# Attention tokens prepared chunk by chunk, and the causal mask of the maximum's blocks moved from TensorE to VectorE

## Chip, cores and metric

One core of a Trainium2 chip runs the whole kernel. The metric is the device time of one execution in microseconds (us). TensorE, VectorE, ScalarE, GpSimd and SyncE run side by side and are ordered by semaphores that the kernel names itself; on each engine the instructions run in the order in which they are written.

## The reference

A tower of two layers over 2048 tokens with 64 features: an embedding lookup, a mamba block, a tree of 255 nodes (`L0_ffn`), causal attention with 8 heads (`L1_attn`) and a mixture of 16 experts. The change lies in the attention and at the seam of the tree and the attention:

```python
h = h + _L0_ffn_ref(_layernorm(h, axis=-1), ...)
h = h + _L1_attn_ref(_layernorm(h, axis=-1), ...)

def _L1_attn_ref(x, Wq, bq, Wk, bk, Wv, bv, Wu, bu):
    q = (x @ Wq + bq).reshape(b, t, h, e)
    k = (x @ Wk + bk).reshape(b, t, h, e)
    v = (x @ Wv + bv).reshape(b, t, h, e)
    scores = jnp.einsum('bihe,bjhe->bhij', q, k) / jnp.sqrt(jnp.asarray(e, jnp.float32))
    scores = jnp.where(j >= i, -jnp.inf, scores)
    scores = jnp.where(i == 0, 0.0, scores)
    att = jax.nn.softmax(scores, axis=-1)
    att = jnp.where(i == 0, 0.0, att)
    out = jnp.einsum('bhij,bjhe->bihe', att, v).reshape(b, t, h * e)
    return out @ Wu + bu
```

## The kernel before

**Tiling.** The 2048 tokens are 16 tiles of 128 (`NT`), or 4 chunks of 512 (`NCH`, one PSUM bank each, `TPC` = 4 tiles). PSUM has eight banks, `ps[:, 0]` to `ps[:, 7]`. Numbers are kept in two parts, a high part rounded to `fp32r` and a low part (what the rounding left), so `vx` holds for each token its normalised features' high part and its low part side by side; transposed, they become `k1` and `k2`.

**The seam.** The tree leaves its results in DRAM (`slots_y`). GpSimd gathers them with 16 indirect DMAs (L708), one a tile, each half counted by a semaphore `s_res`. VectorE zeroes pads (L1798 to L1804), takes the low part of the query weights (L1808) and then handles two halves of eight tiles: add the gathered result to `h1` (L1812), `layernorm` (L1447 to L1462, eight instructions in a chain, each waiting for the one before; in its midst ScalarE takes the square root, L1202, in `ln_std`). After both halves it adds the bias `bub` to `h3` (L1817). GpSimd splits each half into `vx` (L735, L737). TensorE turns the 16 tiles (L999) into banks 0 to 3. ScalarE copies each chunk into `k1` and `k2` (L1353, L1354), VectorE into the lower half of `k1` (L1874). After all of it ScalarE loads the table of Exp, and the queries of the four chunks of head 0 are made (`prep` L1013, L1014 on TensorE; `queries_hi` L1361 on ScalarE, `queries_lo` L1825 on VectorE, `queries` L718 on GpSimd).

**The stream.** A unit is one head and one chunk of 512 queries (32 units). Unit (h, ic) has 4(ic + 1) steps, one for each tile of 128 keys: 40 steps a head, 320 in all. In a step `scores_turned` makes scores (two matmuls, L1052 and L1053, and a `mask_k` matmul, L1056, in the diagonal tiles), ScalarE takes the exponential twice (L1372, L1373), GpSimd forms the low part (L728), and `LAG_V` = 4 steps later `values` multiplies both parts with `vx` (L1071, L1073). The exponentials' tiles `phi`, `pt` and `plo` form a ring of `RING` = 6.

Ahead of a unit its row maxima are needed: `scores_max` makes 4(ic + 1) blocks of scores (L1026) in banks 0 to 2 in turn, and where the block holds the diagonal a second matmul (L1029) adds the mask `mask_q`, the identity times -1e30 above the diagonal. VectorE's `take_max` reduces each block (L1834), then the row (L1838), and splits it into two parts (L1840, L1842); `turn_max` (L1037) turns it with the identity `nident_r`, and `max_row` (L1848) puts it into `q2`, where the scores' second matmul subtracts it. At the end of a unit `project` (L1083) and `add_head` (L1854 to L1864) add its part of the output to `h3`.

**The order** is written out by hand. The dictionaries `max_at`, `turn_at`, `proj_at` and `prep_at` say in which step which block, turn, projection or query product is issued; every engine's loop reads them. For a unit of head 1 to 7, `turn_max` stands two steps after its last block; for head 0 one step.

## Time and profile before

| | us |
|---|---|
| median of three runs | 1016.67 |
| lowest, highest | 1012.29, 1018.91 |
| profiled execution | 1018.24 |
| its span in the profile | 1016.5 |

| engine | busy us | share of the span | instructions |
|---|---|---|---|
| TensorE, matmul (PE) | 794.8 | 78% | 3959 |
| TensorE, weight load (PEld) | 553.5 | 54% | 3960 |
| VectorE (DVE) | 676.0 | 67% | 1251 |
| ScalarE (ACT) | 594.8 | 59% | 1163 |
| GpSimd (POOL) | 635.0 | 62% | 586 |

The seam lies between 370 and 421 us, the attention stream between 421 and about 875 us. Busy time of matmuls is modelled: they are pipelined, and neighbours overlap in it. A share over the whole span mixes stages, so the stretches below are read one by one.

### The profile page before, as it was taken

The page shows a single profiled execution, that of the slowest core. Times are in us where ns is not written, and L with a number is a line of the kernel's source. Part 1 is how long each engine was busy: PE and PEld are TensorE (multiplying, and loading weights), DVE is VectorE, ACT ScalarE, POOL GpSimd, SP SyncE. Part 2 cuts the span into 40 slices and gives each one's busy share as a digit, 9 for nine tenths or more (in the row PEclk, how much of TensorE's full clock was granted, in tenths as well). Part 3 has the DMA queues.
Part 4 walks back from the last instruction along what each step waited for, and adds up shares of the span by engine and source line. Part 5 has one row for each costly group of instructions (what it writes and reads, how often), then busy time and mean ns, then how long its engine had stood idle before and what let it go on. Part 6 is the DMA issues. An engine that isn't in the chain of part 4 may idle for free.

```text
span 1016.5 us, 13228 instructions
## 1 busy us (share of the span) xinstructions
PE 794.8 (78%) x3959; PEld 553.5 (54%) x3960; DVE 676.0 (67%) x1251; ACT 594.8 (59%) x1163; POOL 635.0 (62%) x586
## 2 busy tenths in 40 slices
PE   1648888851559990799999999999999999349993
PEld 1212222231559980476767777677777676245662
DVE  5368999968736645576667676666666762557776
ACT  3446666642424422467776777777767678238882
POOL 7105666610766616278888888989888889405662
PEclk9978999976659975699999999999999999659996
DMA  3600000057010000000000000000000000000000
GB/s 26 138 0 1 0 1 1 1 74 117 19 56 17 15 16 16 1 1 1 1 2 1 1 1 2 1 1 1 1 1 2 0 2 1 0 0 1 1 1 21
DMA packets 32154, 13.74 MB, mean 14 GB/s; under 512 B 27154, under 2 KB 30359, under 8 KB 32090
## 3 DMA queue, kind: packets, MB, share of 16 engines
q1 hardware_dynamic: 30554, 11.29, 5.9%
q0 software_dynamic: 1536, 1.67, 1.3%
q8 instruction: 30, 0.49, 0.2%
q14 instruction: 34, 0.28, 0.1%
HBM read 9.52 MB, written 3.44 MB: 13 GB/s over the span
## 4 chain that ended last, share of the span: by engine, by line
PE 55%; POOL 15%; DVE 15%; ACT 7%; issue 5%; DMA 2%; POOLq 0%; SPq 0%; ACTq 0%; DVEq 0%
POOL arena L652 7%; PE ps L1026 7%; PE ps L1052 6%; PE ps L1071 5%; PE ps L955 5%; PE ps L1053 5%; PE ps L1073 5%; ACT late L1275 3%; PE ps L1162 3%; PE ps L1148 3%; PE ps L936 2%; PE ps L1083 2%; POOL plo L728 2%; POOL slots_x L682 2%; DVE mx L1834 1%
## 5 line engine op out<-in xcount | busy, mean ns | idle before, releaser
L728 POOL TENSOR_TENSOR plo<-arena,phi 128x512 fp32r<-128x512 f32 (+1 forms) x320 | 361.8, 1130 | 68.7 <-ACT arena L1373 32.9
L1834 DVE TENSOR_REDUCE mx<-ps 128x1 f32<-128x512 f32 (+2 forms) x320 | 189.0, 608 | 104.0 <-PE ps L1026 57.5
L1372 ACT ACTIVATE phi<-ps 128x512 fp32r<-128x512 f32 (+1 forms) x320 | 173.1, 541 | 124.8 <-PE ps L1053 76.0
L1373 ACT ACTIVATE arena<-ps 128x512 f32<-128x512 f32 (+1 forms) x320 | 172.2, 538 | 0.0
L652 POOL TENSOR_TENSOR arena<-arena,late 128x512 f32<-128x512 f32 x64 | 81.1, 1268 | 97.8 <-DVE arena L1588 66.2
L1052 PE MATMUL ps<-qk 128*128 128x512 f32 (+1 forms) x320 | 126.4, 395 | 1.9 <-DVE qk L1848 1.9
L1071 PE MATMUL ps<-phi,vx 128*128 128x512 f32 (+1 forms) x320 | 125.4, 392 | 0.0
L1026 PE MATMUL ps<-qk 128*128 128x512 f32 (+2 forms) x320 | 122.2, 397 | 1.4 <-DVE qk L1825 1.4
L1073 PE MATMUL ps<-plo,vx 128*128 128x512 f32 (+1 forms) x320 | 118.3, 370 | 2.7 <-POOL plo L728 2.5
L1053 PE MATMUL ps<-qk 128*128 128x512 f32 (+1 forms) x320 | 117.3, 367 | 0.0
L854 PE MATMUL ps<-arena,ident 128*128 128x512 f32 x128 | 72.3, 647 | 21.7 <-POOL arena L652 21.6
L1588 DVE TENSOR_TENSOR_SCAN arena<-ps,arena 128x512 f32<-128x512 f32 x64 | 80.6, 1261 | 0.0
L1073 PEld LDWEIGHTS ps<-plo,vx 128*128 128x128 f32 x320 | 60.8, 190 | 15.8 <-POOL plo L728 7.7
L767 POOL TENSOR_TENSOR qk<-arena,qk 128x512 fp32r<-128x512 f32 x32 | 41.3, 1290 | 44.0 <-ACT qk L1411 42.7
L1052 PEld LDWEIGHTS ps<-qk 128*128 128x128 f32 x320 | 61.8, 193 | 11.8 <-DVE qk L1848 2.3
L1026 PEld LDWEIGHTS ps<-qk 128*128 128x128 f32 x320 | 61.8, 195 | 11.8 <-issue 3.8
L1071 PEld LDWEIGHTS ps<-phi,vx 128*128 128x128 f32 x320 | 62.0, 194 | 8.4
L1053 PEld LDWEIGHTS ps<-qk 128*128 128x128 f32 x320 | 61.0, 190 | 7.6
L1275 ACT ACTIVATE late<-ps 128x512 f32<-128x512 f32 x64 | 38.2, 597 | 43.1 <-POOL arena L652 42.4
L695 POOL TENSOR_TENSOR arena<-arena 128x768 f32 (+1 forms) x32 | 46.4, 1473 | 25.5 <-PE ps L936 21.3
L1162 PE MATMUL ps<-qk 128*128 128x512 f32 x128 | 51.5, 489 | 0.7 <-POOL qk L767 0.7
L1424 ACT ACTIVATE arena<-ps,b1T 128x512 f32<-128x512 f32 x64 | 44.0, 690 | 11.7 <-PE ps L1148 11.7
(354 smaller groups left out, 1561.1 us busy)
## 6 DMA issues: line engine op xcount, KB each, us to landing
w2a_raw<-in_L_ffn_w2s SPq DMA_DIRECT2D x7, 512.0 KB, 9.2
w<-in_L_ffn_w SPq DMA_DIRECT2D x3, 512.0 KB
slots_x<-arena SPq DMA_DIRECT2D x4, 304.0 KB, 3.1
arena<-slots_x SPq DMA_DIRECT2D x1, 912.0 KB, 4.6
w2a_raw<-in_L_ffn_w2s SPq DMA_DIRECT2D x2, 256.0 KB, 6.5
slots_y<-sq SPq DMA_DIRECT2D x4, 128.0 KB, 2.3
slots_y<-xn SPq DMA_DIRECT2D x4, 128.0 KB, 2.4
out_h<-xn SPq DMA_DIRECT2D x1, 512.0 KB, 3.8
```

What stands on the lines that cost most here:

```text
L652: pool.tensor_tensor(hc[:, g % 4, :], hs[:, g % DS, :], c_sb[:, g % 2, :], ALU.mult).then_inc(s_hc, 1)
L728: pool.tensor_tensor(plo[:, g % RING, lo:BANK], pt[:, g % RING, lo:BANK], phi[:, g % RING, lo:BANK].bitcast(F32), ALU.subtract).then_inc(s ...
L1026: m = pe.matmul(ps[:, g % 3, 0:w], q1[:, h % 2, q0:q0 + P], k1[:, jc * BANK:jc * BANK + w], start=True, stop=jc < ic)
L1052: pe.matmul(ps[:, bank, lo:BANK], k1[:, k * P:(k + 1) * P], q1[:, h % 2, qs], start=True, stop=False)
L1053: m = pe.matmul(ps[:, bank, lo:BANK], k2[:, k * P:(k + 1) * P], q2[:, h % 2, qs], start=False, stop=k < 4 * ic)
L1071: pe.matmul(ps[:, bank, lo:BANK], vx[:, k, :], phi[:, g % RING, lo:BANK], start=(k == 0), stop=False)
L1073: pe.matmul(ps[:, bank, lo:BANK], vx[:, k, :], plo[:, g % RING, lo:BANK], start=False, stop=last)\
L1162: m = pe.matmul(ps[:, 4 + c % 2, :], w2p[:, w, :, :].rearrange("p k e -> p (k e)"), hp[:, k, w % HR, :], start=False, stop=(w == NE - 1 an ...
L1372: act.activation(phi[:, g % RING, lo:BANK], ps[:, 3 + g % 2, lo:BANK], ACT.Exp)
L1373: act.activation(pt[:, g % RING, lo:BANK], ps[:, 3 + g % 2, lo:BANK], ACT.Exp).then_inc(s_ex, 1)
L1588: dve.tensor_tensor_scan(hs[:, k, :], ps[:, 4 + g % 2, :], dbu[:, g % 2, :], hs[:, k, BANK - 1:BANK] if c else 0.0, ALU.mult, ALU.add).the ...
L1834: dve.tensor_reduce(mx[:, n % 2, r, jc:jc + 1], ps[:, g % 3, 0:w], AX_X, ALU.max).then_inc(s_mxd, 1)
```

## The change

1. **Chunks in place of halves.** The gathers are counted by chunk of four tiles. VectorE's `tokens(c)` adds, normalises, adds the bias into `h3` and takes the low part of `vx` for one chunk; ScalarE's `values_hi(c)` takes the square root and the high part. GpSimd no longer splits `vx`. TensorE's `turn_keys(c, bank)` turns one chunk, ScalarE's `keys(c, bank)` makes all three copies (VectorE's copy into `k1` goes to ScalarE).
2. **Earlier unit 0.** The order on each engine is now chunk 0, query product 0, chunk 1, the maxima of unit 0, chunk 2, and then the stream. Chunk 3's transposes come in step 3 (`KEYS_AT`), its key copies on ScalarE in step 4; the query products of units 2 and 3 come in steps 0 and 9. The first `values` of a unit waits for the keys of chunk 3 as soon as step 3 is past.
3. **The mask on VectorE.** `scores_max` is one matmul in every block; `take_max` first adds `mask_q` to the 128 diagonal columns in PSUM, in place, and waits for that before it reduces.
4. **Order.** For the first three units of heads 1 to 7 `turn_max` stands three steps after the last block; a projection that would share a step with a turn is issued one step later.

```diff
@@ -496,13 +496,21 @@
             if n:
-                turn_at[t + (2 if h else 1)] = n
-            proj_at[FIRST[n + 1] + LAG_V + 2] = n
+                turn_at[t + (3 if h and ic < 3 else 2 if h else 1)] = n
             if h:
                 prep_at[HEAD * (h - 1) + (17, 20, 23, 30)[ic]] = n
+        for n in range(NU):
+            t = FIRST[n + 1] + LAG_V + 2
+            proj_at[t + (t in turn_at)] = n
         ot_at = {FIRST[n + 1] + LAG_V - 1: n for n in range(NU)}
...
+        KEYS_AT, prep_at[0], prep_at[9] = 3, 2, 3
+        prep_bank = lambda u: (5, 6, 5, 6)[u] if u < NCH else 5 + u % NCH // 3
+        chunk_tiles = lambda c: slice(c * TPC, (c + 1) * TPC)
         LAG = 6
...
@@ -707,7 +715,7 @@
                     out=res[:, c, :], out_offset=None, in_=slots_y,
-                    in_offset=bass.IndirectOffsetOnAxis(ap=rows[:, c:c + 1], axis=0)).then_inc(s_res[c // HT], 16)
+                    in_offset=bass.IndirectOffsetOnAxis(ap=rows[:, c:c + 1], axis=0)).then_inc(s_res[c // TPC], 16)
...
@@ -729,14 +737,7 @@
-            for h, tiles in enumerate(HALVES):
-                pool.wait_ge(s_xn, 5 + h)
-                xv, vv = xn[:, tiles, 0:E - 1], vx[:, tiles, :]
-                st.did(pool.tensor_copy(vv[:, :, 0:E - 1], xv))
-                st.after()
-                pool.tensor_tensor(vv[:, :, E:2 * E - 1], xv, vv[:, :, 0:E - 1].bitcast(F32), ALU.subtract).then_inc(s_vh, 1)
-                pool.wait_ge(s_vh, h + 1)
-            for c in range(NCH):
+            for c in range(2):
                 queries(c)
...
@@ -991,25 +992,22 @@
-            for c in range(NT):
-                if c % HT == 0:
-                    pe.wait_ge(s_vh, c // HT + 1)
-                if c == 3 * TPC:
-                    pe.wait_ge(s_aql, 1)
-                last = pe.transpose(ps[:, c // TPC, (c % TPC) * P:(c % TPC + 1) * P], vx[:, c, :].bitcast(F32), ident[:, :])
-                if c % TPC == TPC - 1:
-                    last.then_inc(s_xtp, 1)
+            def turn_keys(c, bank):
+                pe.wait_ge(s_vh, c + 1)
+                for r in range(TPC):
+                    m = pe.transpose(ps[:, bank, r * P:(r + 1) * P], vx[:, c * TPC + r, :].bitcast(F32), ident[:, :])
+                m.then_inc(s_xtp, 1)
...
                 cs, hs = slice(c * BANK, (c + 1) * BANK), slice(h * E, (h + 1) * E)
-                if u >= NCH:
-
-                    pe.wait_ge(s_ot, STEPS[step][0])
-                    pe.wait_ge(s_ql, u)
-                elif u >= 2:
-                    pe.wait_ge(s_ql, u - 1)
+                if step >= LAG_V:
+                    pe.wait_ge(s_ot, STEPS[step - LAG_V][0])
+                pe.wait_ge(s_ka, 3 * (c + 1))
+                if u >= 2:
+                    pe.wait_ge(s_ql, u - 1 if u < NCH else u)
                 pe.matmul(ps[0:E, bank, :], aqk[:, hs], k1[:, cs], start=True, stop=False)
...
@@ -1024,9 +1022,7 @@
                 m = pe.matmul(ps[:, g % 3, 0:w], q1[:, h % 2, q0:q0 + P], k1[:, jc * BANK:jc * BANK + w],
-                              start=True, stop=jc < ic)
-                if jc == ic:
-                    m = pe.matmul(ps[:, g % 3, r * P:(r + 1) * P], identb[:, :], mask_q[:, :], start=False, stop=True)
+                              start=True, stop=True)
                 m.then_inc(s_sm, 1)
...
@@ -1066,6 +1062,7 @@
                     pe.wait_ge(s_ql, prepared)
+                    pe.wait_ge(s_ka, turned)
                 last = k == 4 * ic + 3
...
@@ -1086,29 +1083,33 @@
             pe.wait_ge(s_aql, 1)
-            pe.wait_ge(s_ka, 2 * NCH)
-            pe.wait_ge(s_kv, NCH)
             step = -1
+            turn_keys(0, 3)
             prep(0, 5)
+            turn_keys(1, 4)
             for k in range(4):
...
             turn_max(0, 0)
-            for c in range(2, NCH):
-                prep(c, 5 + c % 2)
-
-            n_turned, n_projected, n_prepared = 1, 0, NCH
+            turn_keys(2, 3)
+            pe.wait_ge(s_ka, 9)
+            n_turned, n_projected, n_prepared = 1, 0, 2
             for step in range(LAST_STEP):
...
                 if 0 <= step - LAG_V < NS_ALL:
-                    values(step - LAG_V, n_prepared)
+                    values(step - LAG_V, n_prepared, 12 if step > KEYS_AT else 9)
+                if step == KEYS_AT:
+                    pe.wait_ge(s_ql, n_prepared)
+                    turn_keys(3, 5)
                 if step in prep_at:
-                    prep(prep_at[step], 5 + STEPS[step][0] % 2)
+                    prep(prep_at[step], prep_bank(prep_at[step]))
                     n_prepared += 1
...
@@ -1345,23 +1346,35 @@
             table(ACT.Sqrt, 2)
-            for h, tiles in enumerate(HALVES):
-                ln_std(6 + h, tiles)
-            for c in range(NCH):
+            def values_hi(c):
+                tiles = chunk_tiles(c)
+                ln_std(6 + c, tiles)
+                act.wait_ge(s_xn, 5 + c)
+                act.activation(vx[:, tiles, 0:E - 1], xn[:, tiles, 0:E - 1], ACT.Copy).then_inc(s_vhi, 1)
+            def keys(c, bank):
                 cs = slice(c * BANK, (c + 1) * BANK)
                 act.wait_ge(s_xtp, 2 * NCH + c + 1)
-                act.activation(k1[0:E, cs], ps[0:E, c, :], ACT.Copy).then_inc(s_ka, 1)
-                act.activation(k2[0:E, cs], ps[E:P, c, :], ACT.Copy).then_inc(s_ka, 1)
-            table(ACT.Exp, 6)
+                act.activation(k1[0:E, cs], ps[0:E, bank, :], ACT.Copy).then_inc(s_ka, 1)
+                act.activation(k1[E:P, cs], ps[0:E, bank, :], ACT.Copy).then_inc(s_ka, 1)
+                act.activation(k2[0:E, cs], ps[E:P, bank, :], ACT.Copy).then_inc(s_ka, 1)
...
                 act.wait_ge(s_qkp, u + 1)
-                bank = 5 + (c if h == 0 else c // 3) % 2
-                act.activation(q1[0:E, h % 2, c * BANK:(c + 1) * BANK], ps[0:E, bank, :], ACT.Copy).then_inc(s_qh, 1)
-
-            for c in range(NCH):
-                queries_hi(c)
+                act.activation(q1[0:E, h % 2, c * BANK:(c + 1) * BANK], ps[0:E, prep_bank(u), :], ACT.Copy).then_inc(s_qh, 1)
+            values_hi(0)
+            keys(0, 3)
+            queries_hi(0)
+            values_hi(1)
+            keys(1, 4)
+            queries_hi(1)
+            values_hi(2)
+            keys(2, 3)
+            values_hi(3)
+            table(ACT.Exp, 6)
             for g in range(LAST_STEP):
...
@@ -1377,6 +1390,8 @@
                     act.activation(ot[:, :], ps[:, 6 - n % 2, :], ACT.Copy).then_inc(s_ot, 1)
+                if g == KEYS_AT + 1:
+                    keys(3, 5)
                 if g - 1 in prep_at:
...
@@ -1807,22 +1822,27 @@
                                      ALU.mult, ALU.subtract).then_inc(s_aql, 1)
-            for h, tiles in enumerate(HALVES):
-                dve.wait_ge(s_res[h], HT * 16)
+            dve.wait_ge(s_wa, N_WA)
+            def tokens(c):
+                tiles = chunk_tiles(c)
+                dve.wait_ge(s_res[c], TPC * 16)
                 st.did(dve.tensor_tensor(h1[:, tiles, :], h1[:, tiles, :], res[:, tiles, :], ALU.add))
-                layernorm(h1, xn, 6 + h, tiles)
+                layernorm(h1, xn, 6 + c, tiles)
                 st.after()
                 dve.sem_inc(s_xn, 1)
-            dve.wait_ge(s_wa, N_WA)
-            st.did(dve.tensor_tensor(h3[:, :, :], h1[:, :, :], bub[:, :].unsqueeze(1).to_broadcast([P, NT, E]), ALU.add))
-            st.after()
+                st.did(dve.tensor_tensor(h3[:, tiles, :], h1[:, tiles, :],
+                                         bub[:, :].unsqueeze(1).to_broadcast([P, TPC, E]), ALU.add))
+                dve.wait_ge(s_vhi, c + 1)
+                dve.tensor_tensor(vx[:, tiles, E:2 * E - 1], xn[:, tiles, 0:E - 1],
+                                  vx[:, tiles, 0:E - 1].bitcast(F32), ALU.subtract).then_inc(s_vh, 1)
...
                 cs = slice(c * BANK, (c + 1) * BANK)
-                bank = 5 + (c if h == 0 else c // 3) % 2
                 dve.wait_ge(s_qh, u + 1)
-                dve.tensor_tensor(q1[E:P, h % 2, cs], ps[0:E, bank, :], q1[0:E, h % 2, cs].bitcast(F32), ALU.subtract)\
+                dve.tensor_tensor(q1[E:P, h % 2, cs], ps[0:E, prep_bank(u), :], q1[0:E, h % 2, cs].bitcast(F32), ALU.subtract)\
                    .then_inc(s_ql, 1)
...
@@ -1831,6 +1851,11 @@
                 dve.wait_ge(s_sm, g + 1)
+                if jc == ic:
+                    diag = ps[:, g % 3, r * P:(r + 1) * P]
+                    st.did(dve.tensor_tensor(diag, diag, mask_q[:, :], ALU.add))
+                    st.after()
                 dve.tensor_reduce(mx[:, n % 2, r, jc:jc + 1], ps[:, g % 3, 0:w], AX_X, ALU.max).then_inc(s_mxd, 1)
...
@@ -1867,18 +1892,15 @@
             dve.sem_inc(s_nir, 1)
-            for c in range(NCH):
-                cs = slice(c * BANK, (c + 1) * BANK)
-
-                dve.wait_ge(s_ka, 2 * c + 1)
-                dve.tensor_copy(k1[E:P, cs], ps[0:E, c, :]).then_inc(s_kv, 1)
+            tokens(0)
+            tokens(1)
             queries_lo(0)
...
             max_row(0)
-            for c in range(2, NCH):
-                queries_lo(c)
+            tokens(2)
+            tokens(3)
             for step in range(LAST_STEP + 1):
...
```

## Rows read from the trace of the kernel before

**Rows 1.** The page, chain that ended last: share of the span by engine.

```profile
PE 55%; POOL 15%; DVE 15%; ACT 7%; issue 5%; DMA 2%; POOLq 0%; SPq 0%; ACTq 0%; DVEq 0%
```

**Rows 2.** Stretches: start:end, length, busy us PE, PEld, DVE, ACT, POOL; PEclk, DMA.

```profile
500.00:560.00 60.00, 57.01 (x312) 43.82 (x311) 40.61 (x81) 44.12 (x97) 51.14 (x48) 1.00 0.00 1
...
519.80:541.40 21.60, 20.04 (x109) 15.23 (x108) 14.18 (x27) 16.24 (x35) 20.24 (x18) 1.00 0.00 2
```

**Rows 3.** Timeline of TensorE near 503 us: start us, duration us, engine, line, operation.

```profile
502.54 0.39 PE L1052 MATMUL ps<-qk 128*128 128x512 f32 x1
502.77 0.40 PE L1053 MATMUL ps<-qk 128*128 128x512 f32 x1
...
503.24 0.34 PE L1026 MATMUL ps<-qk 128*128 128x384 f32 x1
503.41 0.23 PE L1029 MATMUL ps<-mask_q,identb 128*128 128x128 bf16 x1
...
503.77 0.39 PE L1053 MATMUL ps<-qk 128*128 128x512 f32 x1
```

**Rows 4.** Groups by shape, 421 to 870 us: count, busy us, mean ns, idle before.

```profile
L728 POOL TENSOR_TENSOR plo<-arena,phi 128x512 fp32r<-128x512 f32 x224 | 289.0, 1290 | 58.4 <-ACT arena L1373 31.7 <-issue 11.6 <-PE ps L1073 1.2
...
L1825 DVE TENSOR_TENSOR qk<-ps,qk 64x512 fp32r<-64x512 f32 x28 | 19.2, 684 | 27.6 <-ACT qk L1361 27.6
...
L1834 DVE TENSOR_REDUCE mx<-ps 128x1 f32<-128x128 f32 x31 | 8.9, 286 | 11.5 <-PE ps L1029 11.2
```

**Rows 5.** Waits, 421 to 870 us: total us, times, longest us.

```profile
DVE qk L1825 <- ACT qk L1361: 27.6, 28, 1.4
...
PE ps L1037 <- DVE mhl L1842: 12.3, 9, 1.6
...
PEld ps L1073 <- POOL plo L728: 6.9, 13, 1.1
...
PE ps L1037 <- DVE late L1864: 3.5, 6, 0.6
```

**Rows 6.** Timeline of VectorE and TensorE around `turn_max`.

```profile
519.02 0.17 DVE L1840 CAST mhl<-mx 128x4 fp32r<-128x4 f32 x1
...
532.48 1.00 DVE L1840 CAST mhl<-mx 128x4 fp32r<-128x4 f32 x1
...
533.73 0.40 PE L1037 MATMUL ps<-nident_r,mhl 128*2 128x128 f32 x4 [1.56 <-DVE mhl L1842]
...
811.62 0.40 PE L1037 MATMUL ps<-nident_r,mhl 128*2 128x128 f32 x4 [1.55 <-DVE mhl L1842]
```

**Rows 7.** Timeline of GpSimd: fourth and last of the 16 gathers.

```profile
378.85 0.94 POOL L708 DMA_INDIRECT cen<-slots_y,rows  x1 [0.30 <-issue]
...
395.04 0.94 POOL L708 DMA_INDIRECT cen<-slots_y,rows  x1 [0.30 <-issue]
```

**Rows 8.** Timeline of VectorE ahead of the stream.

```profile
383.44 0.68 DVE L1808 SCALAR_TENSOR_TENSOR qk<-ps,qk 64x512 fp32r<-64x512 f32 x1
...
397.54 0.94 DVE L1812 TENSOR_TENSOR h<-h,cen 128x512 f32<-128x512 f32 x1 [6.12 <-DMA cen<-slots_y,rows]
...
402.29 0.69 DVE L1462 TENSOR_TENSOR xn<-cen,stat 128x512 f32<-128x512 f32 x1
...
404.39 0.51 DVE L1867 CAST nident_r<-nident 128x128 fp32r<-128x128 f32 x1
```

**Rows 9.** Timeline of ScalarE: the Exp table and the first exponential.

```profile
409.82 1.28 ACT L1198 ACT_TABLE_LOAD   x1
...
421.87 0.60 ACT L1372 ACTIVATE phi<-ps 128x512 fp32r<-128x512 f32 x1 [1.89 <-PE ps L1056]
```

**Rows 10.** Timeline of TensorE: transposes of keys, step 4, third unit.

```profile
406.21 1.97 PE L999 MATMUL ps<-ident,vx 128*128 128x128 f32 x8 [6.26 <-POOL vx L737]
...
429.26 0.50 PE L1052 MATMUL ps<-qk 128*128 128x512 f32 x1 [1.86 <-DVE qk L1848]
...
442.64 0.62 PE L1026 MATMUL ps<-qk 128*128 128x512 f32 x2
```

18 lines of the change are left out of this document (9 added, 9 removed).

## The prediction

> **What bounds the kernel now.** Read first the page's chain that ended last: TensorE carries 55% of it, GpSimd and VectorE 15% each [rows 1]. Then the busy time by stretch: inside the attention stream TensorE is busy 57.0 of 60 us, GpSimd 51.1, VectorE 40.6; between 519.8 and 541.4 us GpSimd is busy 20.2 of 21.6, nearly full [rows 2]. Busy matmul time overlaps itself, so I go by the distance between starts: a 512-column matmul starts 0.23 us after the one before it (502.54 to 502.77). The `mask_q` matmul at 503.41 follows a maximum of 384 columns by 0.17, its usual distance, and with the full scores matmul behind it takes until 503.77: 0.36 for the two, where the scores alone take 0.23. So each `mask_q` matmul costs TensorE's queue 0.13 us [rows 3]. A head of 40 steps repeats: the same stall at `turn_max` shows at 533.73 and at 811.62 us, five heads apart, 55.6 us a head [rows 6].
>
> The stream starts late: GpSimd issues the last of 16 gathers until 395.98, its tokens are added from 397.54 and normalised at 402.98 [rows 7, 8], and 19 us more pass until the first exponential at 421.87 [rows 9].
>
> **The start, walked through.** The sum of one chunk's work on VectorE: before, eight tiles take 397.54 to 402.98, 5.44 us, with an add of 0.94 where the same-sized normalising step takes 0.69 [rows 8]. Six wide instructions shrink from 512 to 256 elements; between the 0.29 of 128 elements and the 0.68 of 512 lies 0.42 [rows 4], so 5.44 - 0.25 - 6 x 0.27 = 3.6. Behind it stand ScalarE's copy to `vx` (0.4) and VectorE's low part (0.42); the `h3` add hides behind the copy: 4.5 us a chunk in all. GpSimd loses the splits; they lay between its gathers and its first query copy, on no path once the gathers end at 396.0.
>
> `tokens(0)` can begin once the pads and the 0.51 us copy of `nident_r` are done: 383.44 + 0.68 + 0.51 = 384.6 [rows 8], later than its four gathers, issued by 379.8 [rows 7]. Values at 389.1; four transposes are half of 1.97 plus a fill, 1.1 [rows 10]; three key copies on ScalarE at some 0.6 each, as its other 512-element reads of PSUM, 1.8 (one more than before, since VectorE's `k1` copy moves there) [rows 9]; query products 1.2 (two 512-column matmuls at 1.2 GHz), high part 0.6: 393.8. Only now does ScalarE come to the Sqrt of chunk 1: `keys(0)` and `queries_hi(0)` stand ahead of it, and VectorE, ready near 391.8, waits in `tokens(1)` with everything behind it. Chunk 1's values come at 395.7, the first queries' low part at 396.5. Four masked maxima of 0.29, 0.42, 0.55 and 0.68, each with a mask add and gaps, take 3.4; the row's maximum, its turn and its copy, with the second queries' low part between, 2.8: 402.7. `tokens(2)` begins there, not when its data lands; values 407.2, turned 408.3, keys 410.1: the stream starts on TensorE near 410.2. `tokens(3)` waits in the same way for a Sqrt behind `keys(2)` and ends at 412.2; the Exp table takes 1.3 [rows 9], so the first exponential stands at 413.2, **8.7 us ahead**.
>
> Most of that is given back. Unit 1's eight maxima start on VectorE only at 412.2 and take 4 x 0.72 + 2.1 + 4 x 0.31 = 6.2; `queries_lo(2)` among them 0.7, the row maximum 0.7; `turn_keys(3)` slips in on TensorE meanwhile. Turn, two maxima of unit 2 and `max_row(1)` take 3.0: step 4 near 422.8, against 429.26 [rows 10]: 6.4 ahead. At step 4 the first `values` now waits for all keys: the exponential pair of step 4 (1.2) and three copies (1.8) after scores that take 0.5. TensorE stands until 426.4, where before it went straight on, half a microsecond after 429.26: 3.4 ahead. `prep(3)`, which stood ahead of the stream, costs 0.6 in it. So the third unit begins **2.5 us ahead** of 442.64 [rows 10]. In steps 12 to 21 VectorE has two maxima a step and is nearly full: four mask adds of 0.31 and their gaps come out 1 us later. Net of the start: **1.5 us**.
>
> **The masks.** 128 `mask_q` matmuls go, 16 a head; the 16 of units 0 to 3 are in the walk. For the other 112: 112 x 0.13 = **14.6 us**, if TensorE sets the pace there. VectorE gets 128 adds over 128 columns of PSUM. The trace has no such add; the bounds are the 0.29 of a 128-column reduction out of PSUM as the lower end and, as the upper, that plus the 0.83 by which a cast of four elements grows, from 0.17, when it shows 1.00 beside a running GpSimd subtraction [rows 4, 6]. I take 0.28 plus 0.03 of wait, since the queries' low part, also PSUM with one SBUF operand, shows 0.68 for 512 columns without spread. That is 16 x 0.31 = 5 us a head. VectorE has 60 - 40.6 = 19.4 idle in 60 us [rows 2], so 18 a head: covered. Without that cover it costs 0.31 each, 35 us in all.
>
> The Trainium skill, GPSIMD Engine Reference, Specifications, says that GpSimd shares its SBUF interfaces with VectorE and contends with its instructions of two SBUF inputs or in a 2-port mode. By that rule the mask add, which reads PSUM and one SBUF tensor, stays at the low end.
>
> The Trainium skill, TensorE: Matmul & The Clock Gate, Back-to-back issue gap, puts an isolated 128-column matmul at 128/2.4 + 2.5, about 56 ns. By it the 112 masks are an estimated 6 us; here the spacing of starts says 0.13 each [rows 3], and the measurement decides.
>
> **The turns.** For units 0 to 2 of heads 1 to 7 `turn_max` moves one step later. The row shows what it waits for: `mhl`, 12.3 us in nine waits, the longest 1.6 [rows 5], and 1.55 where the pattern repeats [rows 6]. One step is about 1.2 us (55.6/40 is 1.39, less the turns and projections), and the last block before it is diagonal, 0.31 dearer: the stall falls from 1.55 to about 0.6, 7 x 0.95 = **6.6 us**. The turn of each fourth unit stays two steps behind and waits for VectorE's head add (3.5 us in six waits, [rows 5]): 0.31 more, 7 times, **-2.2 us**. Projections moved one step keep their distance; `add_head`, queued behind them, has slack.
>
> **GpSimd as the next limit.** A full subtraction is 1.29 us [rows 4] plus a gap, against five matmuls of 0.23. In 519.8 to 541.4 GpSimd has no room, while seven masks (0.9) and the stall (0.95) leave TensorE's path. The products of a step come four steps after its scores, and that lead swallows most; I take off 0.3 a head, **-2 us**.
>
> Sum: 1.5 + 14.6 + 6.6 - 2.2 - 2 = 18.5 us. The profiled execution took 1018.24 us (span 1016.5), 1.6 above the median of 1016.67; 1018.24 - 18.5 = 999.7. I say **1000 us**. Nothing before 383 or after the stream changes.
>
> **Rivals.**
> - *GpSimd or the chains hold the stream.* If unit 2's and 3's steps are GpSimd's, a head gains only the four masks outside (0.5) and GpSimd's idle 1: 7 x 1.5 + 1.5 = 12, 1006.2. If a mask was worth only half of 0.13, the sum is 18.5 - 7.3 = 11.2, 1007.0. For it: the 20.2 of 21.6; against: TensorE's weight loads wait only 6.9 us for GpSimd in the whole stream, thirteen times [rows 5]. Chance 0.28, 1006 to 1011.
> - *The early start is kept.* If the head's own slack absorbs the wait for the keys, 8.7 stays in place of 1.5: 992.5. Against it: VectorE has to do the same maxima, and starts them late. Chance 0.11.
> - *Slower: VectorE becomes the bound.* If the mask add is held by GpSimd's instruction as the cast is, it costs 0.29 + 0.83 = 1.1. VectorE then needs 37.6 (40.6 x 55.6/60) + 16 x 1.1 = 55.2 a head plus its waits for ScalarE's queries, 27.6 in 28 [rows 5], four a head, 4: 59.2 against 55.6, 7 x 3.6 = 25 slower, 1043. It decides from (55.6 - 41.6)/16 = 0.87 us an add. Chance 0.09 (the low part's steady 0.68 speaks against it).
> - *The forecast*, 995 to 1005: 0.52.
>
> **Numbers.** One per cent, about what a measurement of this kernel can tell from no change, is 10 us: faster is below 1006.5. Faster: 0.50 of the forecast's 0.52, the early start's 0.11 and 0.03 of the GpSimd case; same: 0.25 of that, and 0.02; slower 0.09. The range for eight in ten leaves out VectorE as the bound and half of the early start: 992 to 1011.
>
> **What would show it.** The first exponential near 413 and the third unit's first matmul near 440; a TensorE gap of some 3 us at the first `values`; no 0.13 between a diagonal maximum and the next scores; mask adds of 0.28 us, at most; the stall of 1.55 at `turn_max` down to 0.6; a head at 53.2 us (55.6 - 2.4). The prediction is wrong if mask adds show up to 1.1, if GpSimd waits appear in front of the low products in every head, or if the head stays at 55.6.

## The result, and the profile after

The changed kernel takes 1004.05 us in the median of four runs (1000.83 to 1008.99), beside 1017.32 for the kernel before on the same chip: a ratio of 0.9879, 95% interval 0.9854 to 0.9904, so 1.2% faster. The prediction was 1000 us. Timed once more (nine runs, below) it gave 1006.96 beside 1016.86, ratio 0.9926 (0.9900 to 0.9953). One of the nine took 2183.29 us, and one of the eleven runs of the kernel before that stand beside the last experiments 1191.85; such slow runs are left out of every ratio. The two intervals barely overlap; the gain is put at 0.7 to 1.2%.

The profiled execution took 1000.83 us. The page's busy times, and its chain that ended last by engine (the answer to [rows 1]):

```profile
PE 778.5 (78%) x3831; PEld 543.7 (54%) x3832; DVE 708.7 (71%) x1400; ACT 599.6 (60%) x1173; POOL 626.7 (63%) x582
...
PE 51%; DVE 19%; POOL 12%; ACT 10%; issue 5%; DMA 1%; POOLq 0%; ACTq 0%; DVEq 0%
```

VectorE's part of the chain rose from 15 to 19%, TensorE's fell from 55 to 51%.

**Which stretch is compared.** The two profiled spans differ by 17.4 us (1016.5 and 999.1), but not all of that is the change. VectorE starts to zero the pads of the seam at 375.21 us in the one and at 369.76 in the other, ahead of everything that was edited, and the same changed kernel profiled a second time starts them at 374.88. So I count from that start to the start of the last projection: **496.49 us before, 485.79 after, 10.70 less**. The second profile of the changed kernel has 485.75. What lies behind the last projection (144.8 and 143.5) comes up at the end of the experiments. The earlier start of the pads shows in whole runs too: in three of the fourteen profiles of this document they start at 369.5 to 369.8, and each of these runs is the fastest of its kernel's. The 1000.83 us of the profiled execution owe 5 us to it, and a median depends on how many of its runs started early.

Cut at every fortieth exponential, the stretch divides so:

| | first exponential | 41st exponential ("end of head 0") | a head, mean of six | the rest | stretch |
|---|---|---|---|---|---|
| before | 46.66 | 109.85 | 55.57 | 53.20 | 496.49 |
| after | 38.10 | 110.66 | 53.72 | 52.83 | 485.79 |
| difference | -8.56 | +0.81 | -1.85 (six: -11.14) | -0.37 | -10.70 |

The first two columns are counted from the pads' start. All of the gain lies in the six heads in the middle. The stream starts 8.56 us earlier and nothing of it is left at the end of head 0; the rest gains next to nothing. The cut goes by exponentials, and a head's maxima are made ahead of it, in steps 22 to 59 counted from the start of the head before. So of the 128 masks 26 lie ahead of the "end of head 0" (ten of them head 1's), 16 in each of the six, and 6 in the rest; the stall of 1.55 [rows 6] lies once in head 0 and once in each of the six.

**The start after.** Timeline of ScalarE (start us, duration us, engine, line, operation, and in brackets the idle time and what ended it), the answer to [rows 9]:

```profile
407.86 0.60 ACT L1385 ACTIVATE phi<-ps 128x512 fp32r<-128x512 f32 x1
...
419.48 0.60 ACT L1385 ACTIVATE phi<-ps 128x512 fp32r<-128x512 f32 x1 [6.51 <-PE ps L1049]
...
421.67 0.59 ACT L1360 ACTIVATE qk<-ps 64x512 fp32r<-64x512 f32 x1
```

Timeline of TensorE, the answer to [rows 10]:

```profile
418.23 0.79 PE L1048 MATMUL ps<-qk 128*128 128x512 f32 x1 [1.67 <-DVE qk L1873]
422.37 0.76 PE L1068 MATMUL ps<-phi,vx 128*128 128x512 f32 x1 [2.92 <-issue]
...
436.76 0.71 PE L1024 MATMUL ps<-qk 128*128 128x512 f32 x2
...
441.39 0.50 PE L1024 MATMUL ps<-qk 128*128 128x512 f32 x1 [1.62 <-DVE mx L1859]
...
455.23 0.40 PE L1033 MATMUL ps<-nident_r,mhl 128*2 128x128 f32 x4 [1.62 <-DVE mhl L1867]
```

After four steps ScalarE idles 6.51 us, since step 4's scores wait for unit 1's maxima; then the first `values` (422.37) waits 2.92 us, and the third key copy that it waits for ends at 422.26. The third unit starts at 436.76. Two stalls of 1.62 follow within it, both for VectorE. The first has its reason on VectorE's timeline, where the head add of unit 0 (two SBUF tiles) stands between the maxima; after, then before:

```profile
439.26 1.48 DVE L1889 TENSOR_TENSOR late<-late,on 128x256 f32<-128x256 f32 x1
```

```profile
442.81 0.42 DVE L1864 TENSOR_TENSOR late<-late,on 128x256 f32<-128x256 f32 x1
```

It took 1.48 us where it took 0.42, and the maximum that TensorE waits for at 441.39 starts behind it, at 440.66. The projection ahead of this add is one of those that the new order issues a step later.

**One head after**, all stalls of TensorE in it, the answer to [rows 6]:

```profile
649.81 1.08 PE L1080 MATMUL ps<-wu,ot 128*128 128x65 f32 x8 [0.80 <-issue]
...
670.12 0.40 PE L1033 MATMUL ps<-nident_r,mhl 128*2 128x128 f32 x4 [0.66 <-DVE late L1889]
...
688.11 0.33 PE L1024 MATMUL ps<-qk 128*128 128x128 f32 x1 [0.60 <-DVE mx L1859]
689.82 0.50 PE L1024 MATMUL ps<-qk 128*128 128x512 f32 x1 [0.17 <-DVE mx L1859]
```

The 1.55 at `turn_max` is gone. In its place TensorE waits at the ring of three banks for VectorE's maxima, 0.60 and 0.17.

**VectorE after.** Groups by shape, 421 to 870 us, as in [rows 4], and then the waits of the same stretch, as in [rows 5]:

```profile
L736 POOL TENSOR_TENSOR plo<-arena,phi 128x512 fp32r<-128x512 f32 x223 | 287.5, 1289 | 55.0 <-ACT arena L1386 29.1 <-issue 8.6 <-PE ps L1070 2.1
...
L1857 DVE TENSOR_TENSOR ps<-ps,mask_q 128x128 f32<-128x128 f32 x120 | 35.0, 291 | 22.4 <-PE ps L1024 21.3
...
L1845 DVE TENSOR_TENSOR qk<-ps,qk 64x512 fp32r<-64x512 f32 x29 | 19.8, 684 | 24.7 <-ACT qk L1365 24.7
...
L1859 DVE TENSOR_REDUCE mx<-ps 128x1 f32<-128x128 f32 x30 | 8.7, 292 | 1.0
```

```profile
DVE qk L1845 <- ACT qk L1365: 24.7, 28, 1.4
...
PE ps L1024 <- DVE mx L1859: 6.9, 15, 1.6
...
PE ps L1033 <- DVE late L1889: 5.6, 7, 1.5
...
PEld ps L1070 <- POOL plo L736: 5.0, 9, 1.1
...
PE ps L1033 <- DVE mhl L1867: 1.6, 1, 1.6
```

The mask add takes 0.291 us on average, and TensorE's waits for `mhl` fell from 12.3 us in nine to 1.6 in one. GpSimd's subtraction still takes 1.289, and the weight loads wait no longer for it than before (6.9, now 5.0). Stretch, with the columns of [rows 2]:

```profile
500.00:560.00 60.00, 57.67 (x304) 44.29 (x303) 43.47 (x95) 46.01 (x100) 53.35 (x49) 1.00 0.00 1
```

### The profile page after: what moved, and what is told of

The parts are those of the page before. It is cut to its first block, busy times and chain, and to the rows that moved or that the text cites. A ratio compares the mean times of both kernels' runs of the same rounds, so it can differ in the third digit from the quotient of the medians.

```text
span 999.1 us, 13159 instructions
## 1 busy us (share of the span) xinstructions
PE 778.5 (78%) x3831; PEld 543.7 (54%) x3832; DVE 708.7 (71%) x1400; ACT 599.6 (60%) x1173; POOL 626.7 (63%) x582
## 4 chain that ended last, share of the span: by engine, by line
PE 51%; DVE 19%; POOL 12%; ACT 10%; issue 5%; DMA 1%; POOLq 0%; ACTq 0%; DVEq 0%
POOL arena L660 8%; PE ps L1024 6%; PE ps L1048 5%; PE ps L1068 5%; PE ps L956 5%; PE ps L1049 5%; PE ps L1070 5%; ACT late L1276 3%; PE ps L1163 3%; PE ps L1149 3%; PE ps L1080 3%; PE ps L937 2%; DVE mx L1859 2%; ACT arena L1386 2%; POOL slots_x L690 2%
## 5 line engine op out<-in xcount | busy, mean ns | idle before, releaser
L1048 PE MATMUL ps<-qk 128*128 128x512 f32 (+1 forms) x320 | 121.8, 381 | 2.5 <-DVE qk L1873 1.7
L1049 PE MATMUL ps<-qk 128*128 128x512 f32 (+1 forms) x320 | 117.6, 368 | 0.0
L1857 DVE TENSOR_TENSOR ps<-ps,mask_q 128x128 f32<-128x128 f32 x128 | 37.3, 292 | 23.6 <-PE ps L1024 22.5
```

Source lines behind the costliest of these rows:

```text
L1048: pe.matmul(ps[:, bank, lo:BANK], k1[:, k * P:(k + 1) * P], q1[:, h % 2, qs], start=True, stop=False)
L1049: m = pe.matmul(ps[:, bank, lo:BANK], k2[:, k * P:(k + 1) * P], q2[:, h % 2, qs], start=False, stop=k < 4 * ic)
```

## The experiments

All numbers of this table are from one profile each, in us, counted and cut as above ("first exponential" and "end of head 0" from the pads' start). "Changed" and "before" in the first column say from which kernel the edit starts.

| kernel | first exponential | end of head 0 | a head | the rest | stretch |
|---|---|---|---|---|---|
| changed, second profile | 38.09 | 110.65 | 53.71 | 52.82 | 485.75 |
| changed, start of before | 47.34 | 111.68 | 53.73 | 53.02 | 487.09 |
| changed, masks on TensorE | 37.78 | 109.02 | 54.55 | 52.86 | 489.16 |
| before, masks on VectorE | 47.32 | 113.11 | 54.44 | 52.96 | 492.73 |
| before, no masks | 45.92 | 107.49 | 54.48 | 52.79 | 487.15 |
| before, turns moved | 46.61 | 108.89 | 54.55 | 52.86 | 489.04 |
| changed, masks of head 0 on TensorE | 38.04 | 110.62 | 53.73 | 52.83 | 485.84 |
| changed, second add behind each mask | 39.43 | 113.31 | 55.76 | 53.38 | 501.24 |
| changed, GpSimd's full steps cut by a quarter | 38.10 | 108.15 | 53.64 | 48.50 | 478.50 |
| changed, no wait for keys | 38.08 | 105.98 | 53.72 | 52.99 | 481.30 |
| the same, low parts shared at the end | 38.08 | 105.96 | 53.71 | 49.47 | 477.71 |

### The parts, one by one

**Start of before.** The changed kernel with the old seam and start; masks on VectorE and turns as changed.

```diff
-                    turn_keys(3, 5)
...
+            for h, tiles in enumerate(HALVES):
+                dve.wait_ge(s_res[h], HT * 16)
...
-            tokens(0)
-            tokens(1)
```

> The changed kernel with the old start: tokens in two halves, all keys and all four query products of head 0 ahead of the stream; the mask on VectorE and the turns as in the changed kernel. Compared by the time from the memset of the pads (the start of the seam) to the span's end: before 641.3 us, after 629.3. Theory A (the chunked start gives nothing in the end, since what it gains is lost at the first values, at the 1.2 GHz clock and in VectorE's maxima): 628 to 631, first exponential as before. Theory B (the start is worth the 1.5 us of the prediction or more, and something in the head lost time): 632 or more.

Measured: median 1009.88 of nine, ratio 0.9919 (0.9896 to 0.9942), stretch 487.09. The start by chunks is worth **1.30 us** of the stretch, of which 1.02 show at the end of head 0. Of 9.2 us by which the first exponential moves, that is all that lasts.

**Masks back on TensorE.** The changed kernel with

```diff
-                              start=True, stop=True)
+                              start=True, stop=jc < ic)
+                if jc == ic:
+                    m = pe.matmul(ps[:, g % 3, r * P:(r + 1) * P], identb[:, :], mask_q[:, :], start=False, stop=True)
...
-                if jc == ic:
...
-                    st.did(dve.tensor_tensor(diag, diag, mask_q[:, :], ALU.add))
-                    st.after()
```

> The changed kernel with the mask of the maximum's blocks back on TensorE. Theory A (a mask is worth 0.13 us of TensorE's queue, and GpSimd takes little back): a head of about 55.2 us against 53.7 after, the seam to the end 641 or more. Theory B (the mask is worth about half of it, and the turns' move did the rest): a head near 54.5, seam to end 636. Theory C (VectorE's adds cost as much as they save): head 53.7, 629.

Measured: median 1010.32 of ten, ratio 0.9945 (0.9924 to 0.9966), stretch 489.16. Moving the masks gains 3.37 us: 0.83 a head, six times, less 1.64 that head 0 loses. At its place a mask does cost what was read. This is TensorE's timeline of the kernel with masks on TensorE:

```profile
523.24 0.33 PE L1024 MATMUL ps<-qk 128*128 128x384 f32 x1
523.42 0.23 PE L1027 MATMUL ps<-mask_q,identb 128*128 128x128 bf16 x1
523.46 0.47 PE L1050 MATMUL ps<-qk 128*128 128x512 f32 x1
523.77 0.39 PE L1051 MATMUL ps<-qk 128*128 128x512 f32 x1
```

and the same block in the changed kernel:

```profile
518.70 0.33 PE L1024 MATMUL ps<-qk 128*128 128x384 f32 x1
518.87 0.50 PE L1048 MATMUL ps<-qk 128*128 128x512 f32 x1
519.21 0.40 PE L1049 MATMUL ps<-qk 128*128 128x512 f32 x1
```

From the maximum's start to the second scores matmul it is 0.53 with the mask and 0.51 without it here: the narrow mask hid in a gap that the 384-column block leaves anyway. Between 500 and 780 us, where scores of full width follow, the medians with and without are 0.47 and 0.39 (128 columns), 0.53 and 0.40 (256), 0.53 and 0.45 (384), 0.68 and 0.47 (512): 0.13 on average. And a whole head tells the same: its length less TensorE's stalls is 54.55 - 1.25 = 53.30 with masks and 53.72 - 2.25 = 51.47 without, 1.83 or 16 x 0.114. But the stalls grew by 1.00 (0.57 at the ring, 0.34 ahead of the projection, 0.10 at the fourth turn), so 0.83 is left, **0.05 a mask**.

The Trainium skill, TensorE: Matmul & The Clock Gate, Back-to-back issue gap, gives beside the isolated gap a sustained spacing of 81 ns for a weight load with its 128-column matmul; the 0.114 us found here lie above both.

**Turns alone.** The kernel before, with

```diff
-                turn_at[t + (2 if h else 1)] = n
-            proj_at[FIRST[n + 1] + LAG_V + 2] = n
+                turn_at[t + (3 if h and ic < 3 else 2 if h else 1)] = n
...
+        for n in range(NU):
+            t = FIRST[n + 1] + LAG_V + 2
+            proj_at[t + (t in turn_at)] = n
```

> The kernel before with only the turns of the queries' low parts and the projection moved one step, masks on TensorE and the half-wise start as before. Prediction's own price: 7 turns x 0.95 less 0.31 a head, so the head goes from 55.56 to between 54.8 and 54.9. Theory from the run with masks put back on TensorE: 54.5 to 54.6 (1.0 a head). Rival: the stall only moves from the turn to the ring's wait for the maximum and the head stays at 55.3 to 55.6, so that the 1.0 came with the start by chunks.

Measured: 1009.6 us in one run, stretch 489.04, a head 54.55. All stalls of one head in this kernel:

```profile
656.03 1.08 PE L1086 MATMUL ps<-wu,ot 128*128 128x65 f32 x8 [0.46 <-issue]
...
676.50 0.40 PE L1040 MATMUL ps<-nident_r,mhl 128*2 128x128 f32 x4 [0.60 <-DVE late L1867]
...
696.77 0.50 PE L1029 MATMUL ps<-qk 128*128 128x512 f32 x1 [0.20 <-DVE mx L1837]
```

This edit of the order alone gains **1.02 a head** and most of what the whole change gains: 6.1 us over six heads, of 7.45 in the stretch. Another 0.96 of it shows at the end of head 0, since the turn of head 1's second unit, with its stall of 1.54, lies there. Besides `turn_max` the edit moves the projections that would share a step with it, one in each head, and that of unit 0; no run parts the two. On top of the masks on VectorE the same edit gains 5.64 (492.73 to 487.09, the run with the start of before): less than 7.45, and still the largest part. The stall of 1.55 became one of 0.20 at the ring, and the projection's fell from 0.84 to 0.46. The stalls fell by 1.74 and the head only by 1.02; 0.7 came back in the spacing of the matmuls, and where was not found. In head 0 a stall came that the kernel before doesn't have, 1.56 at the ring, with masks still on TensorE and the old start: it is the one that the changed kernel shows at 441.39, and VectorE's head add takes 1.49 there in this run too.

**Masks alone, and no masks.** The kernel before with the mask add on VectorE (the edit below and, in `take_max`, the add), and the kernel before with the mask left out of the maximum's blocks (the edit below alone):

```diff
-                              start=True, stop=jc < ic)
-                if jc == ic:
-                    m = pe.matmul(ps[:, g % 3, r * P:(r + 1) * P], identb[:, :], mask_q[:, :], start=False, stop=True)
+                              start=True, stop=True)
```

> The kernel before with nothing changed but the mask of the maximum's blocks, added by VectorE. A head took 55.6 us before. Theory A (masks carry nearly all of the gain of a head): head 53.9 to 54.2, the stall at the turn grown by 0.3. Theory B (the masks are worth half): head near 54.8.

> The kernel before without any mask in the maximum's blocks: the mask_q matmul and its addition are left out altogether, so the row maximum is taken over future tokens too. It shows what the mask costs TensorE with no work given to VectorE. Theory A (0.13 each, nothing takes it back): head 55.6 - 2.1 = 53.5. Theory B (GpSimd's subtractions hold the stream as soon as TensorE gets faster): head 54.3 or more, with GpSimd nearly without gaps. A difference to the run with the mask on VectorE is VectorE's price.

Measured: 1012.9 and 1007.47 us in one run each, a head 54.44 and 54.48. So in a head, in the old order, VectorE's adds cost nothing at all, and what a mask is worth without any of VectorE's cost is 1.09/16 = **0.07 us**, not the 0.13 of its place. With the turns moved no run leaves the masks out, and what the adds cost there was not measured by itself. One stall of each, first masks on VectorE, then no masks, shows a part of the reason:

```profile
699.01 0.41 PE L1035 MATMUL ps<-nident_r,mhl 128*2 128x128 f32 x4 [1.69 <-DVE mhl L1845]
```

```profile
690.52 0.41 PE L1035 MATMUL ps<-nident_r,mhl 128*2 128x128 f32 x4 [1.68 <-DVE mhl L1840]
```

TensorE reaches the turn earlier and waits longer, 1.69 and 1.68 for the 1.55 of [rows 6]. All stalls of a head together grew by 0.24, so of the 1.0 that is missing (16 x 0.13 = 2.1, and 1.09) this is a quarter; the other part lies in the spacing of the matmuls. In head 0 it is another matter: masks on VectorE end it at 113.11, no masks at 107.49, 5.6 us apart. There VectorE's adds, 26 of 0.31 with the ten of head 1, are in part on the path: TensorE's stalls there are 8.86 us with them and 6.43 without. Part of it is the granted clock, which fell once more in the first run: in the 4 us that start 69 us behind the pads it is 0.57 there and 1.00 in the other.

### How near VectorE and GpSimd are

**A second instruction behind each mask add**, a product with ones in the same 128 columns:

```diff
                     st.did(dve.tensor_tensor(diag, diag, mask_q[:, :], ALU.add))
                     st.after()
+                    st.did(dve.tensor_tensor(diag, diag, onesb[:, :], ALU.mult))
+                    st.after()
```

> The changed kernel with a second instruction of the same shape behind each mask add (the diagonal columns times one), 0.3 us more of VectorE 16 times a head. Head after: 53.7 us. Theory A (VectorE has room in a head, and what it costs shows only where the turns and the ring of three banks wait): head 54.3 to 55, and head 0 longer by 3 or more. Theory B (covered altogether): head 53.7. Theory C (VectorE is the bound already): head 58.5, that is 16 x 0.3 = 4.8 more.

Measured: 1025.73 us in one run, stretch 501.24, a head 55.76. Sixteen instructions of 0.31 are 5.0 us of VectorE a head; 2.0 of them show. The adds of the change were taken in almost for nothing, the next ones are not: VectorE's slack is used up at places, though not on average (47.9 of 60 us busy in this run).

**GpSimd's work cut by a quarter in every full step**: there the low part of the last 128 queries isn't formed.

```diff
+                hi = BANK if lo or g < RING else BANK - P
...
-                pool.tensor_tensor(plo[:, g % RING, lo:BANK], pt[:, g % RING, lo:BANK],
+                pool.tensor_tensor(plo[:, g % RING, lo:hi], pt[:, g % RING, lo:hi],
```

> The changed kernel with GpSimd's subtraction of full steps shortened from 512 to 384 columns (the low parts of the last 128 queries of a block are left as they stood), 1.29 to about 1.0 us each. Head after: 53.7 us. Theory A (GpSimd, without a gap for 31 us of each head, takes back part of what the masks free): head 53.0 or less. Theory B (GpSimd hides, and a mask is simply worth less than 0.13 us of TensorE): head 53.6 to 53.7; only the last 40 steps, where no maxima are left, get shorter.

Measured: 1002.72 us in one run, a head 53.64, 0.08 less than the changed kernel's. GpSimd is busy 44.95 of 60 us where it was 53.35, and the head doesn't notice. But the rest behind the seventh head takes 48.50 where it took 52.83. In the last head VectorE and TensorE have no maxima for a next head, and there GpSimd sets the pace. One more sign of it: in the last head `turn_max` waits 1.49 for VectorE's head add in the changed kernel and not at all with masks on TensorE, and yet the rest takes 52.83 and 52.86. Head 0 got shorter as well, by 2.5 us: the stall at its fourth unit's turn fell from 1.62 to 0.66, and the clock rose for good 55.6 us behind the pads for 58.9. These two were not told apart.

### Head 0

**Masks of head 0 on TensorE**, the others on VectorE:

```diff
-                              start=True, stop=True)
+                              start=True, stop=jc < ic or n >= NCH)
+                if jc == ic and n < NCH:
+                    m = pe.matmul(ps[:, g % 3, r * P:(r + 1) * P], identb[:, :], mask_q[:, :], start=False, stop=True)
...
-                if jc == ic:
+                if jc == ic and n >= NCH:
```

> The changed kernel with the masks of head 0's four units back on TensorE, those of the other heads on VectorE. Pads to last projection: after 485.8 us. Theory A (VectorE's adds cost only where it has two maxima a step, in head 0: with all masks on TensorE head 0 was 1.65 us shorter up to the fourth unit's projection): 484.1, the ring stall near step 14 and the turn of unit 3 shorter. Theory B (VectorE costs evenly in all heads): 485.4 or more.

Measured: 1006.18 us in one run, head 0 ends at 110.62, as in the changed kernel (110.66). The stall at the ring stayed (1.54), that at the fourth unit's turn fell from 1.62 to 0.63, and nothing of it is left at the end. Yet with all masks on TensorE, whose instructions in head 0 are the same but for the ten masks of head 1, it ended at 109.02. What differs between those two is the granted clock: it stood at 1.2 GHz from 34 to 58 us behind the pads in the one, and was at 2.4 GHz for some 6 us from 38 on and again from 56 on in the other. So the 1.64 that the masks seem to cost head 0 can't be divided between VectorE and the clock.

**No wait for the fourth chunk's keys.** The first unit's values need only chunk 0:

```diff
-                    values(step - LAG_V, n_prepared, 12 if step > KEYS_AT else 9)
+                    values(step - LAG_V, n_prepared, 12 if step >= FIRST[1] + LAG_V else 9)
```

> The changed kernel, but the first values of unit 0 (step 4) wait for the keys of chunks 0 to 2 alone; those of chunk 3 are waited for from step 8 on, where unit 1's values need their bank. Measured from the memset of the pads to the last projection: before 496.5 us, after 485.8. Theory A (the 2.9 us in which TensorE stands there are lost time): 483.0 to 483.5. Theory B (VectorE's maxima and the pending clock set steps 4 to 21, so the stall is made up behind it): 485 to 485.8.

> The kernel of the run that took away only the wait of unit 0's first values for the fourth chunk's keys, timed. If the 4.7 us seen in one profile belong to the edit (2.9 us of waiting and some 2 us from the granted clock that comes back earlier), the stretch is 481 again and its median lies 3 to 6 us below the changed kernel's 1004. If the clock's part was chance, as theory B has it, the stretch is 482.5 to 484 and the median 1001 to 1002.

Measured: 1006.00 us and a stretch of 481.13 in the first, single run, 481.30 in the second profile, 4.5 us less than the changed kernel. Timeline of TensorE in the second:

```profile
424.47 0.79 PE L1048 MATMUL ps<-qk 128*128 128x512 f32 x1 [1.67 <-DVE qk L1873]
425.49 0.63 PE L1068 MATMUL ps<-phi,vx 128*128 128x512 f32 x1
```

The wait of 2.92 is gone and nothing else comes in its place. The other 1.6 us go with the clock. Stretches of the changed kernel (the column before the last two is the granted clock, as a share of 2.4 GHz):

```profile
420.00:424.00 4.00, 1.63 (x5) 1.37 (x6) 0.30 (x1) 2.22 (x5) 1.26 (x1) 0.50 0.00 0
424.00:428.00 4.00, 4.00 (x13) 3.42 (x12) 2.22 (x6) 1.86 (x4) 1.28 (x1) 0.50 0.02 4
428.00:432.00 4.00, 4.00 (x21) 2.98 (x19) 3.69 (x8) 3.20 (x7) 2.79 (x3) 0.92 0.00 0
```

and of the kernel without the wait, the same distances from the pads:

```profile
426.30:430.30 4.00, 4.00 (x17) 3.40 (x16) 2.66 (x7) 3.93 (x9) 1.81 (x2) 0.76 0.02 4
430.30:434.30 4.00, 4.00 (x20) 2.46 (x19) 3.91 (x8) 3.67 (x8) 3.77 (x4) 1.00 0.00 0
```

TensorE, idle for over half of the time ahead of and in the first of these stretches, stood at 1.2 GHz until 428.6 in the changed kernel, 59 us behind the pads. Without the wait the clock rises to 2.4 GHz within the stretch that starts 50 us behind them, at 52, some 7 us earlier. From the first values on TensorE works 6.3 us at the lower clock in the one and 2.7 in the other; half of the difference, 1.8 us, is an estimate of what that costs. The median is 1004.41 of six, ratio 0.9865 (0.9836 to 0.9893): the whole run doesn't show the 4.5 us beside the changed kernel's 0.9879. For that the changed kernel was timed again:

> The changed kernel once more, timed in five rounds, to be held against the kernel whose first values don't wait for the fourth chunk's keys. The stretch from the pads' memset to the last projection should be 485.8 again (within 0.3). Theory C, that what lies behind the stream follows the time at which the stream ends, with the clock: 143.5 us behind the last projection again, so that the other kernel's 147.0 took back 3.5 of its 4.6 us, and the medians lie about 1 us apart (ratio 0.987 to 0.989). Rival: both 143.5 and 147.0 are found with either kernel by chance; then the ratio is 0.990 to 0.992, some 4 us above the other kernel's.

Measured: 1006.96, ratio 0.9926 (0.9900 to 0.9953), stretch 485.75. Behind the last projection lie 143.5 us in both profiles; in both of the kernel without the wait 147.1. That is as theory C has it, and it takes back 3.5 of the 4.5. The other profiles agree: where two stretches are alike within 0.2 us, so are the parts behind them within 0.4 (143.5 with masks of head 0 on TensorE, stretch 485.84; 143.6 and 143.6 behind 489.04 and 489.16; 147.1 and 146.7 behind 487.09 and 487.15), and over all fourteen they lie between 143.5 and 147.4 without order. It is the clock once more. The stretches that start 20 and 40 us behind the last projection, first in the changed kernel, then in the one without the wait:

```profile
875.55:879.55 4.00, 3.32 (x28) 3.19 (x28) 0.00 (x0) 3.46 (x6) 0.29 (x1) 0.93 0.00 0
895.55:899.55 4.00, 3.22 (x25) 2.39 (x22) 2.03 (x3) 2.29 (x4) 0.00 (x0) 0.91 0.02 4
```

```profile
877.36:881.36 4.00, 3.32 (x16) 3.19 (x16) 0.00 (x0) 3.46 (x6) 0.30 (x1) 0.50 0.00 0
897.36:901.36 4.00, 3.85 (x25) 3.76 (x26) 1.38 (x3) 1.17 (x2) 0.00 (x0) 0.50 0.00 0
```

With the one the clock rises in the first of them for some 4 us, under 28 matmuls, and in the second for good; with the other both run at 1.2 GHz, with 16 matmuls in the first. Counted from the pads the lasting rise comes at the same moment in both kernels, 526.5 and 526.6 us behind them, though the one's stream ended 4.5 us sooner. The timed ratios however lie 0.6% apart and not the 0.1% that this leaves, which is nearer to the rival. The single times suggest why: of the six without the wait two are at 999.01 and 999.26 and four between 1004.36 and 1006.18; of the changed kernel's, five lie between 1005.89 and 1006.96 and three between 1009.03 and 1011.77. The middles of the four and of the five are 1.3 us apart, near the 1.0 that theory C leaves, and the rest is how many runs fell into which group. That is a reading of the times and not shown, since only one run of each was profiled; how much of the 4.5 us a whole run shows stays open.

### The version that beats both

The kernel without the wait, and in the last head every second full-width subtraction from step 300 on given to VectorE, with a semaphore of its own:

```diff
+        SHARE = [g for g in range(300, NS_ALL) if g % 2 and STEPS[g][1] <= 4 * UNITS[STEPS[g][0]][1]]
...
+                if step - 1 in SHARE:
+                    g = step - 1
+                    dve.wait_ge(s_ex, g + 1)
+                    dve.wait_ge(s_av, g - RING + 1)
+                    dve.tensor_tensor(plo[:, g % RING, :], pt[:, g % RING, :], phi[:, g % RING, :].bitcast(F32),
+                                      ALU.subtract).then_inc(s_pd, 1)
```

> The changed kernel with two edits. First, unit 0's first values no longer wait for the fourth chunk's keys (as in the run that took that wait away alone: 481.1 us from the pads' memset to the last projection, against 485.8 for the changed kernel). Second, from step 300 on, every second full-width subtraction of the exponentials' low part is issued by VectorE and not by GpSimd. Theory (GpSimd paces the last 40 steps at about 1.36 us a step, since VectorE has no masks or maxima left there and TensorE waits for low parts): the stretch shrinks by a further 3 to 4.5 us, to 477 to 478, what the run with GpSimd's work cut by a quarter gained there. Rival: VectorE's subtraction of two SBUF tiles and GpSimd's hold each other up, so the pair is no faster than one alone: 480 or more. By whole runs: about 993 to 997 if the first holds, 998 or more if not.

Measured: **999.15 us** in the median of six (994.01 to 1000.33), ratio 0.9827 (0.9804 to 0.9850), below both intervals of the changed kernel. The stretch is 477.71, the rest behind the seventh head 49.47 for 52.99. GpSimd in the last head without the sharing (timeline) has no gap but one:

```profile
829.18 6.50 POOL L736 TENSOR_TENSOR plo<-arena,phi 128x512 fp32r<-128x512 f32 x6
836.00 9.54 POOL L736 TENSOR_TENSOR plo<-arena,phi 128x512 fp32r<-128x512 f32 x7 [0.31 <-ACT arena L1386]
```

TensorE and GpSimd count the shared steps accordingly (not shown). With the sharing, groups by shape from 790 to 850 us:

```profile
L740 POOL TENSOR_TENSOR plo<-arena,phi 128x512 fp32r<-128x512 f32 x27 | 34.8, 1290 | 9.0 <-ACT arena L1393 6.6 <-POOL plo L740 0.7 <-PE ps L1077 0.3
...
L1918 DVE TENSOR_TENSOR plo<-arena,phi 128x512 fp32r<-128x512 f32 x6 | 5.5, 913 | 8.4 <-ACT arena L1393 4.8 <-PE ps L1077 3.5
```

Six subtractions moved are enough for 3.5 us: 9.54/7 = 1.36 a step was GpSimd's pace. The part behind the last projection takes 145.0 us here for 147.1, so of the 5.3 us between the two medians about 2.0 lie there. GpSimd's own stay at 1.290 beside VectorE's of 0.913. The Trainium skill, Perfetto Trace Analysis, Optimizing Scalar/DVE Operations, warns that moving work between these two might not help since they share a port; here, for six instructions at the end, it did.

## Why the prediction was right or wrong

The direction and the range held: 1004.05 and 1006.96 for 1000 in 992 to 1011. The sum of 18.5 us did not: its stretch shrank by 10.70. That the first timing came so near to 1000 is in part luck, since one of its four runs began the seam 5 us early, ahead of everything that was edited. The missing 7.8 are found by putting the predicted terms where their instructions lie: in each of the six heads 17.0/7 = 2.43, 14.6 in all, and 11.14 measured, 3.4 missing; at the end of head 0 the start's 1.5, ten masks of head 1 (1.3), one turn (0.95) and GpSimd's share (-0.3), 3.45, where 0.81 was lost, 4.3 missing; in the rest six masks less one turn's price, 0.47, and 0.37 measured. Against its own steps:

- **First exponential 8.7 us ahead**: 8.56. The chunk of 4.5 us, the Sqrt behind the copies and `tokens(2)` behind the row's maximum were as walked.
- **Given back**: step 4 was to be 6.4 ahead and is 5.6 (48.47 us behind the pads' start, for 54.05); the first values 3.4 and 2.0; the third unit 2.5 (by its own terms 3.4 - 0.6 = 2.8) and 0.4 (67.00 for 67.43). The wait for the keys was to be some 3 us and is 2.92. The walk had no clock in it behind the first values, and that stayed at 1.2 GHz until 428.6; the run without the wait shows 1.6 us that go with it. Net 1.5 was predicted for the start; taken alone it is 1.30 with the masks on VectorE, and 0.1 lost with them on TensorE (489.04 for the turns alone, 489.16 with the new start).
- **Head 0 behind the third unit**: one microsecond was allowed for VectorE's two maxima a step. The timeline above shows 1.62 at the ring and 1.62 at the fourth unit's turn. With masks back on TensorE the stalls at the same places are 1.56 and 0.63, so the second is one that the adds made, 1.0. The first is there with the turns alone and not in the kernel before: the order made it, with the head add that takes 1.48 behind two maxima. The step that failed here is the one by which moved projections keep their distance and `add_head` has slack.
- **Masks 112 x 0.13 = 14.6**: the step that failed. The price at the place was right (0.13 by the medians, 0.114 by a head's length less its stalls), but the sum took the whole of it to the end. In the six heads it was 0.07 a mask where nothing took its place on VectorE, and 0.05 on top of the moved turns. The rival "a mask worth only half of 0.13", which has 0.28 together with GpSimd's, is what came: its sum of 11.2 lies beside the 10.70.
- **Mask add 0.28 + 0.03, covered**: 0.291, from 0.276 to 0.300. The cover of 18 us a head was there on average, and before the turns moved the adds cost a head nothing. With them moved, TensorE waits for VectorE at the ring, 0.60 and 0.17, where it waits 0.20 with the masks on TensorE. The mean idle time didn't say that.
- **Turns 6.6 - 2.2 = 4.4**: 7.45 by the run with them alone (0.96, 6.1 and 0.33), 5.64 on top of the masks. In the run alone the 1.55 went down to 0.20, not to 0.6, and the stall ahead of the projection fell too; in the changed kernel 0.60 and 0.17 are left of it. The price of 0.31 at each fourth turn was 0.10 in the six heads, and in the last 1.49, where GpSimd hides it.
- **GpSimd -2 as the next limit**: wrong. A quarter less in its full steps gives a head 0.08, so the 20.2 busy of 21.6 us were no limit; that the lead of four steps swallows it is the prediction's own argument, and fits. It is a limit in the last head, where the prediction had no word of it, and that the 0.47 came out near 0.37 is luck.
- **Nothing after the stream changes**: no instruction does, but the part behind it took 144.8 us before and 143.5 after, with the clock. These 1.2 us of the gain stand in no term.
- **VectorE becomes the bound (1043)**: no mask add was held by GpSimd. The doubled mask shows how far it was: 2.0 us a head for 5.0 more on VectorE.

Step by step from the kernel before, turns, then start, then masks, the stretch goes 496.49, 489.04, 489.16, 485.79: 7.45 gained, 0.12 lost, 3.37 gained. So to the 18.5 the turns add 3.1 and GpSimd its 2.0, while masks take off 11.2 and the start 1.6. That is 10.7. In another order (masks, turns, start: 492.73, 487.09, 485.79) the parts are 3.76, 5.64 and 1.30; what a part is worth depends on what stands before it, and the masks stay below a third of their 14.6 in both. The total is nearer than its terms, because errors of both signs stand in it.
